# Node filter of a graph network: rows re-dealt to partitions, and its element-wise work moved between engines

### What does this kernel compute?

```python
def shifted_softplus(x):
    return jax.nn.softplus(x) - LOG2
...
agg = jax.ops.segment_sum(x_ij, idx_i, num_segments=n_atoms)
out = shifted_softplus(agg @ W_o1.T + b_o1)
out = out @ W_o2.T + b_o2
return out
...
x = x + _L1_gnn_ref(h, edge_attr_20, src, dst, edge_weight, ...)
```

### What was edited?

The rows of a step are dealt so that a partition holds four neighbouring rows (one run of four rows in memory) instead of one row of each of four tiles. VectorE, not ScalarE, copies the turned sums out of PSUM. GpSimd no longer adds the bias to the old rows: it adds the two halves of the softplus, which VectorE did. The bias b_o2 enters the second product's PSUM bank through one bf16 product with three rows (b_o2 split into three bf16 parts, prepared once). VectorE's max now comes before its addition, with -log 2 folded in. ScalarE writes 1/sqrt(degree) straight into the stored tile, in place of a VectorE copy. `z`, `soft`, `ssp` and `lnd` get four buffers; `degree` keeps two, and `count` keeps its text. The order of stages changes on VectorE and ScalarE.

```diff
@@ in load_constants, at the end of VectorE's program
+            whole, v, link = k.B["L1_gnn_b_o2"][0:3, :], nc.vector, Chain(dve, s_third, None)
+            dve.wait_ge(s_const, 6)
+            link(v.memset(k.ones3[:, :], 1.0))
+            link(v.tensor_copy(part[:, 0, :], whole))
...
+            link(v.scalar_tensor_tensor(k.bias3[:, :], part[:, 2, :], k.ident[0:3, 2:3], rest3[:, 1, :], ALU.mult, ALU.add))
@@ in filter_nodes
+    z, soft, ssp = (sb(n, [P, 4, T, P]) for n in ("z", "soft", "ssp"))
+    degree, lnd = sb("degree", [P, 2, T]), sb("lnd", [P, 4, T])
...
+        n = rest if isinstance(i, int) and i == STEPS - 1 else T * P
+        on_chip = tile[0:n // T, s, :, 0:width]
+        dram = rows[bass.ds(i * T * P, n), 0:width].rearrange("(p t) w -> p t w", t=T)
+        sp.dma_start(*((dram, on_chip) if store else (on_chip, dram))).then_inc(sem, 16)
...
         @block.gpsimd
-            def add_bias(i, s):
-                take(pool, s_x[s], 32 if isinstance(i, int) and i == STEPS - 1 else 16)
-                pool.tensor_tensor(x[:, s, :, :], x[:, s, :, :], k.B["L1_gnn_b_o2"].unsqueeze(1).to_broadcast([P, T, D]), ALU.add).then_inc(s_biased, 1)
-            every_round(pool, ((0, add_bias),))
+            for i in range(STEPS):
+                s = i % 4
+                pool.wait_ge(s_act, i + 1)
+                pool.wait_ge(s_z, i + 1)
+                if i >= 4:
+                    pool.wait_ge(s_second, i - 3)
+                pool.tensor_tensor(ssp[:, s, :, :], z[:, s, :, :], soft[:, s, :, :], ALU.add).then_inc(s_ssp, 1)
         @block.vector
+            def copy_sums(i, s):
+                dve.wait_ge(s_turned, i + 1)
+                if known(i, 2):
+                    dve.wait_ge(s_first, i - 1)
+                v.tensor_copy(agg_t[:, s % 2, :, :], bank(k.ps_a, s)).then_inc(s_agg_t, 1)
+
             def positive(i, s):
                 dve.wait_ge(s_first, i + 1)
-                if known(i, 2):
-                    dve.wait_ge(s_ssp, i - 1)
-                v.tensor_scalar(flat(z[:, s % 2, :, :]), flat(bank(k.ps_b, s)), k.o1_bias[:, 0:1], 0.0, ALU.add, ALU.max).then_inc(s_z, 1)
-
-            def soften(i, s):
-                dve.wait_ge(s_act, i + 1)
-                dve.wait_ge(s_z, i + 1)
-                if known(i, 2):
-                    dve.wait_ge(s_second, i - 1)
-                v.scalar_tensor_tensor(ssp[:, s % 2, :, :], z[:, s % 2, :, :], -LOG2, soft[:, s % 2, :, :], ALU.add, ALU.add).then_inc(s_ssp, 1)
+                if known(i, 4):
+                    dve.wait_ge(s_ssp, i - 3)
+                v.tensor_scalar(flat(z[:, s, :, :]), flat(bank(k.ps_b, s)), floor[:, 0:1], lift[:, 0:1], ALU.max, ALU.add).then_inc(s_z, 1)
...
-                v.tensor_copy(y[:, s, :, AUX], inv_root[:, s, :])
                 v.tensor_tensor(y[:, s, :, 0:D], bank(k.ps_c, s), x[:, s, :, :], ALU.add).then_inc(s_out, 1)
...
-            every_round(dve, ((2, positive), (5, finish), (0, count), (3, soften)))
+            every_round(dve, ((1, copy_sums), (5, finish), (0, count), (2, positive)))
         @block.scalar
-            def copy_sums(i, s):
-                act.wait_ge(s_turned, i + 1)
-                if known(i, 2):
-                    act.wait_ge(s_first, i - 1)
-                sc.activation(agg_t[:, s % 2, :, :], bank(k.ps_a, s), ACT.Copy).then_inc(s_agg_t, 1)
...
             def log_degree(i, s):
                 act.wait_ge(s_degree, i + 1)
-                if known(i, 2):
-                    act.wait_ge(s_root, i - 1)
-                sc.activation(lnd[:, s % 2, :], degree[:, s % 2, :], ACT.Ln).then_inc(s_lnd, 1)
+                if known(i, 4):
+                    act.wait_ge(s_root, i - 3)
+                sc.activation(lnd[:, s, :], degree[:, s % 2, :], ACT.Ln).then_inc(s_lnd, 1)
...
-                sc.activation(inv_root[:, s, :], lnd[:, s % 2, :], ACT.Exp, scale=-0.5).then_inc(s_root, 1)
+                sc.activation(y[:, s, :, AUX], lnd[:, s, :], ACT.Exp, scale=-0.5).then_inc(s_root, 1)
...
-            every_round(act, ((1, copy_sums), (2, root), (1, log_degree), (2, soften)))
+            every_round(act, ((2, soften), (5, root), (1, log_degree)))
         @block.tensor
             def second(i, s):
-                pe.wait_ge(s_ssp, i + 1)
                 if known(i, 2):
                     pe.wait_ge(s_out, i - 1)
+                t.matmul(bank(k.ps_c, s), k.ones3[:, :], k.bias3[:, :].unsqueeze(1).to_broadcast([3, T, D]), start=True, stop=False, skip_group_check=True)
+                pe.wait_ge(s_ssp, i + 1)
                 for j in range(T):
-                    last = t.matmul(bank(k.ps_c, s)[:, j, :], ssp[:, s % 2, j, :], k.W["L1_gnn_W_o2"], start=True, stop=True)
+                    last = t.matmul(bank(k.ps_c, s)[:, j, :], ssp[:, s, j, :], k.W["L1_gnn_W_o2"], start=False, stop=(j == T - 1), skip_group_check=True)
```

More of the change, by code:

```diff
@@ L140, in load_constants @@
     k.o1_bias = k.sb("o1_bias", [P, 1])
+    k.ones3, k.bias3 = k.sb("ones3", [3, P], BF16), k.sb("bias3", [3, D], BF16)
     k.conv_bias, parts = k.sb("conv_bias", [P, 1]), k.own("conv_bias_parts", [P, 2])
     k.raw = k.own("raw", [P, len(mats), P])
+    part, rest3 = k.own("part", [3, 3, D], BF16), k.own("rest3", [3, 3, D])
+    s_third = k.sem("s_third")
     s_const, s_load, s_pe, s_sum = k.sem("s_const"), k.sem("s_load"), k.sem("s_pe"), k.sem("s_sum")
@@ L201, in _ @@
             dve.wait_ge(s_sum, n_mats + 4)
+            whole, v, link = k.B["L1_gnn_b_o2"][0:3, :], nc.vector, Chain(dve, s_third, None)
+            dve.wait_ge(s_const, 6)
+            link(v.memset(k.ones3[:, :], 1.0))
+            link(v.tensor_copy(part[:, 0, :], whole))
+            link(v.tensor_tensor(rest3[:, 0, :], whole, part[:, 0, :], ALU.subtract))
+            link(v.tensor_copy(part[:, 1, :], rest3[:, 0, :]))
+            link(v.tensor_tensor(rest3[:, 1, :], rest3[:, 0, :], part[:, 1, :], ALU.subtract))
+            link(v.tensor_copy(part[:, 2, :], rest3[:, 1, :]))
+            link(v.tensor_scalar(rest3[:, 0, :], part[:, 0, :], k.ident[0:3, 0:1], None, ALU.mult))
+            link(v.scalar_tensor_tensor(rest3[:, 1, :], part[:, 1, :], k.ident[0:3, 1:2], rest3[:, 0, :], ALU.mult, ALU.add))
+            link(v.scalar_tensor_tensor(k.bias3[:, :], part[:, 2, :], k.ident[0:3, 2:3], rest3[:, 1, :], ALU.mult, ALU.add))
 def zero_rows(sp, k, table, sem):
@@ L822, in filter_nodes @@
     agg, x, y = sb("agg", [P, 4, T, W]), sb("x", [P, 4, T, D]), sb("y", [P, 4, T, W])
-    agg_t, z, soft, ssp = (sb(n, [P, 2, T, P]) for n in ("agg_t", "z", "soft", "ssp"))
-    degree, lnd, inv_root = sb("degree", [P, 2, T]), sb("lnd", [P, 2, T]), sb("inv_root", [P, 4, T])
+    agg_t = sb("agg_t", [P, 2, T, P])
+    z, soft, ssp = (sb(n, [P, 4, T, P]) for n in ("z", "soft", "ssp"))
+    floor, lift = sb("floor", [P, 1]), sb("lift", [P, 1])
+    degree, lnd = sb("degree", [P, 2, T]), sb("lnd", [P, 4, T])
     s_agg, s_x = [k.sem(f"{name}_agg{s}") for s in range(4)], [k.sem(f"{name}_x{s}") for s in range(4)]
     s_stored = [k.sem(f"{name}_stored{s}") for s in range(4)]
-    (s_turned, s_agg_t, s_first, s_z, s_soft, s_act, s_ssp, s_second, s_biased, s_out, s_degree, s_lnd, s_root, s_pad) = (
+    (s_turned, s_agg_t, s_first, s_z, s_soft, s_act, s_ssp, s_second, s_out, s_degree, s_lnd, s_root, s_pad) = (
         k.sem(f"{name}_{n}") for n in (
-            "turned", "agg_t", "first", "z", "soft", "act", "ssp", "second", "biased", "out", "degree", "lnd", "root", "pad"))
+            "turned", "agg_t", "first", "z", "soft", "act", "ssp", "second", "out", "degree", "lnd", "root", "pad"))
     rest = N - (STEPS - 1) * T * P
+    assert rest % T == 0
     def bank(ps, s):
@@ L846, in uses @@
     def uses(i, s, slots):
-        return (i - s % slots) * (16 // slots) + 16 + (16 if isinstance(i, int) and i == STEPS - 1 else 0)
+        return (i - s % slots) * (16 // slots) + 16
     def every_round(eng, stages):
@@ L889, in store @@
                 sp.wait_ge(s_out, i + 1)
+                sp.wait_ge(s_root, i + 1)
                 move(sp, y, s, out, i, s_stored[s], W, store=True)
@@ L912, in count @@
                 v.tensor_scalar(degree[:, s % 2, :], agg[:, s, :, AUX], 1.0, 1.0, ALU.add, ALU.max).then_inc(s_degree, 1)
+            def copy_sums(i, s):
[3 more added lines that the diff above has]
+                v.tensor_copy(agg_t[:, s % 2, :, :], bank(k.ps_a, s)).then_inc(s_agg_t, 1)
             def positive(i, s):
                 dve.wait_ge(s_first, i + 1)
-                if known(i, 2):
-                    dve.wait_ge(s_ssp, i - 1)
-                v.tensor_scalar(flat(z[:, s % 2, :, :]), flat(bank(k.ps_b, s)), k.o1_bias[:, 0:1], 0.0, ALU.add, ALU.max).then_inc(s_z, 1)
-            def soften(i, s):
-                dve.wait_ge(s_act, i + 1)
-                dve.wait_ge(s_z, i + 1)
-                if known(i, 2):
-                    dve.wait_ge(s_second, i - 1)
```

(38 more changed lines are left out.)

### Where does the old version spend its time?

How to read it: one execution, slowest core, us unless ns; L and a number is a source line. 1 busy time by engine, 2 the same in 40 slices (tenths; PEclk the granted TensorE clock), 3 DMA queues, 4 the chain that set the end, 5 groups by cost and what they waited for, 6 DMA issues and landing times. The chain is left out here.

```text
span 4801.0 us, 125663 instructions
## 1 busy us (share of the span) xinstructions
PE 4167.0 (87%) x28688; PEld 3586.0 (75%) x28689; DVE 3813.0 (79%) x12382; ACT 3061.4 (64%) x8460; POOL 3213.8 (67%) x3407
## 2 busy tenths in 40 slices
PE   2899999799999957777778775999969999969998
PEld 1899999799999945666666654666658888858887
DVE  4899999465666657777777774999969999968887
ACT  0899999543333335555555553999955555559887
POOL 1777776377777747777777774444478888657774
PEclk9899999899999967777776776999979999989999
DMA  1687777598898834444444444999948888879997
GB/s 57 190 247 244 244 246 244 164 269 253 258 266 259 261 80 69 70 70 69 69 70 70 70 68 98 302 299 298 299 121 197 194 196 197 191 176 254 252 251 198
DMA packets 1528946, 891.62 MB, mean 186 GB/s; under 512 B 142413, under 2 KB 1472368, under 8 KB 1528792
## 3 DMA queue, kind: packets, MB, share of 16 engines
q1 hardware_dynamic: 1409623, 733.23, 54.8%
q0 software_dynamic: 119168, 156.70, 18.9%
HBM read 538.09 MB, written 351.47 MB: 185 GB/s over the span
## 5 line engine op out<-in xcount | busy, mean ns | idle before, releaser
L1251 DVE TENSOR_TENSOR select<-lane,place 128x1024 f32<-128x1024 f32 x784 | 955.2, 1219 | 23.0 <-PEq L118 15.0
L619 POOL DMA_INDIRECT sums<-summed,sidx x392 | 617.1, 1574 | 285.6 <-DMA sums<-summed,sidx 223.0
L1324 POOL DMA_INDIRECT stage<-x,src_col x392 | 445.3, 1136 | 279.4 <-issue 141.0
L1754 POOL DMA_INDIRECT stage<-table,src_col x392 | 496.1, 1266 | 100.3 <-issue 75.5
L1594 POOL DMA_INDIRECT stage<-table,src_col x392 | 397.3, 1013 | 152.8 <-issue 145.8
L1962 POOL DMA_INDIRECT stage<-table,src_col x392 | 399.8, 1020 | 130.8 <-issue 126.2
L1483 PE MATMUL ps_c<-ring,select 128*128 x3136 | 479.8, 276 | 0.0
L1692 PE MATMUL ps_c<-ring,select 128*128 x3136 | 478.8, 275 | 0.0
L735 ACT ACTIVATE h<-rows,shift,rstd 128x128 f32<-128x128 f32 x392 | 171.8, 485 | 470.0 <-DVE shift L651 470.0
L1915 PEld LDWEIGHTS ps_c<-ring,select 128*128 128x128 f32 x3136 | 382.5, 192 | 95.2 <-issue 95.2
L2026 PEld LDWEIGHTS ps_c<-ring,select 128*128 128x128 f32 x3136 | 382.7, 192 | 94.5 <-issue 94.5
(11 more groups left out here) (235 smaller groups left out, 12184.3 us busy)
## 6 DMA issues: line engine op xcount, KB each, us to landing
table<-y SPq DMA_DIRECT2D x390, 264.0 KB, 4.8
node_x<-table SPq DMA_DIRECT2D x390, 264.0 KB, 3.9
table<-y SPq DMA_DIRECT2D x390, 256.0 KB, 3.2
sums<-zeros SPq DMA_DIRECT2D x195, 264.0 KB
agg<-sums SPq DMA_DIRECT2D x195, 264.0 KB, 5.1
node_x<-x SPq DMA_DIRECT2D x195, 256.0 KB, 3.0
node_x<-table SPq DMA_DIRECT2D x195, 256.0 KB
res<-x SPq DMA_DIRECT2D x195, 256.0 KB
```

Source lines behind the costliest of these rows:

```text
L619: pool.indirect_dma_start(out=sums, out_offset=bass.IndirectOffsetOnAxis(ap=sidx[:, s, q:q + 1], axis=0), in_=summed[:, s, q, :], in_offse ...
L1251: return v.tensor_tensor(select[:, slot, :, :], k.lane[:, :].unsqueeze(1).to_broadcast([P, T * B, P]), k.place[:, bass.ds(i * T * B, T * B ...
L1324: pool.indirect_dma_start(out=stage[:, s, q, :], out_offset=None, in_=table, in_offset=bass.IndirectOffsetOnAxis(ap=k.src_col[:, e * B + q ...
L1754: pool.indirect_dma_start(out=stage[:, s, q, :], out_offset=None, in_=table, in_offset=bass.IndirectOffsetOnAxis(ap=k.src_col[:, e * B + q ...
```

### How fast was the old version?

| what | value |
|---|---|
| median of 3 runs | 4807.11 us (4799.17 to 4810.56) |
| the profiled execution, its time | 4802.77 us |
| the profiled execution, its span | 4801.0 us |
| mean granted TensorE clock over the span | 0.902 of full speed |
| stretch 3200 to 3300 us: PE (TensorE) busy | 91.98 us, clock 1.00 |
| same stretch: DVE (VectorE) busy | 96.56 us |
| same stretch: ACT (ScalarE) busy | 95.37 us |
| same stretch: POOL (GpSimd) busy | 47.42 us |
| same stretch: moved by DMA | 298 GB/s |
| TensorE `second` L1000, 3000 to 3400 us | 171.2 us busy, 26.8 us idle ahead of it, 24.9 us of that ended by ssp L925 |

### What happened to the run time?

Slower: a run takes 6.2% more time than it did.

The changed kernel took 5099.56 us (5094.46 to 5108.52, 4 runs) against 4804.34 us of the kernel before on the same chip. The ratio is 1.0616 (95% interval 1.0601 to 1.063): 295 us slower.

The account below looks back on a forecast made before the run. A loop across VectorE and ScalarE was to bound the node filter at 3.2 us a round, 0.53 us more than before: 104 us over 196 rounds, plus perhaps 2 us for bias preparation, giving 4912 us (range 4888 to 4950 us).

Parts of the forecast that it names:

- The bound moves off VectorE and ScalarE: Node filter: by busy time alone both fall to about 2.1 us a round, and TensorE, busy 2.49 us, would bound.
- the ring: Node filter: z, three softplus functions, root, logarithm, count and next z follow each other once a round, 3.2 us, nothing overlapped.
- The loop: Node filter: count r waits for the logarithm of step r-2, issued behind a softplus needing z; 3.2 us a round.
- The sum of the loop, 3.2 us a round: Node filter: 2.85 us, plus 0.29, plus up to 0.16, less about 0.1 for overlap; 0.53 us more than before.
- start of z to the end of the third function: Node filter, VectorE's z through ScalarE's three softplus functions: 2.85 us of each round, from the timeline before the change.
- to the start of the count (root, logarithm, less 0.1 for overlap): Node filter, ScalarE: root and logarithm add 0.29 us a round; back-to-back instructions overlap by about 0.1 us.
- start of the count to the next z: Node filter, VectorE: the degree count, ahead of the next z, adds up to 0.16 us a round.
- The 2 us put down for the preparation of the bias: Preparing the bias for the second product's PSUM bank: perhaps 2 us added to the kernel.
- The longer runs in the transfers gain nothing: Node filter loads: longer memory runs save no time, since no engine there waits for loads.
- The way to the other side: Node filter: logarithm gets through ahead of softplus, TensorE bounds at 2.6 us a round, 4792 us; faster given chance 0.07.
- A lower TensorE clock: TensorE: new gaps might lower its clock and put the time above 4912 us; no size or separate chance given.

### Why was the prediction wrong in its size?

The forecast was slower, 4912 us, for a loop across VectorE and ScalarE; the kernel took 5099.56 us, above the range of 4888 to 4950 us.

The main cause of the measured outcome is the order of stages that the change gave to VectorE and ScalarE. On ScalarE the logarithm of the degree stands behind the softplus; the degree count on VectorE, which has two buffers, waits for that logarithm and stands ahead of z (VectorE's half of the softplus); and ScalarE's softplus waits for z. So z, three softplus functions, root, logarithm and count ran one after the other once a round. With the two orders altered and nothing else, the kernel took 1.0009 (0.9996 to 1.0021) of the time of before, where the change took 1.0616.

**The bound moves off VectorE and ScalarE: right, but not reached.** The prediction said that by busy time alone VectorE and ScalarE would fall to about 2.1 us a round and TensorE would bound. With both orders altered TensorE does, busy for 300.00 of 300 us. VectorE and ScalarE are then busy for 2.08 and 2.26 us a round; the prediction's own subtractions give 1.9 and 2.0 us and not 2.1. In the change the ring kept TensorE at 71.31 of 100 us.

**The loop: right.** The prediction named the ring and the wait that closes it. Putting root and logarithm ahead of the softplus, and nothing else, cut the filter from 817.2 to 639.3 us; leaving the order and giving the degree four buffers cut it to 639.4 us.

**The sum of the loop, 3.2 us a round: wrong, measured 4.18 us.** Three terms, from the timeline of the changed kernel:

| term | predicted, us | measured, us |
|---|---|---|
| start of z to the end of the third function | 2.85 | 2.89 |
| to the start of the count (root, logarithm, less 0.1 for overlap) | 0.19 | 0.50 |
| start of the count to the next z | 0.16 | 0.79 |

The difference of 0.98 us, times 196 rounds, is 192 us, about the 188 us by which the forecast was low: 123 us from the third term, 61 us from the second, 8 us from the first. Either of the two larger ones alone would have put the kernel above the range. (3.2 less 2.68 us is 0.52 us and not the 0.53 us written, about 102 us for 104 us. The 2 us put down for the preparation of the bias no run shows: the filter's first product came 1.1 us later than before, and from run to run its start moves between 2938 and 2966 us.)

The step that failed is "the count adds up to 0.16 us", the third term. It priced the count at what it took before, at a moment when GpSimd stood idle. The change sets GpSimd's softplus addition off at the end of the third function (it starts at 3308.19 us), 0.42 us ahead of the count, and the count then lasts until the addition is over: 0.87 us, its end (3309.48 us) within 0.02 us of the addition's. With the degree put into PSUM, and all else as in the change, the count ran during the addition in 0.17 us and a round took 3.49 us, with the loop still closed. The Trainium skill's page "SBUF — State Buffer", section "Who interferes with whom", says that VectorE and GpSimd share a pair of SBUF ports, that a `tensor_scalar` can run in a two-port mode that takes this pair, and that whichever of the two comes second is then blocked until the other's instruction is over. These traces agree, with 0.87 us against 0.17 us; the mode itself they do not show.

The sign was in the trace before the change: VectorE's copy of four elements a partition took 648 ns in the mean, and a count of the same shape 161 ns.

```profile
3203.43 1.28 POOL L900 TENSOR_TENSOR x<-x,bias 128x512 f32<-128x512 f32 x1 [1.61 <-POOLq L58]
...
3203.88 0.86 DVE L933 COPY y<-inv_root 128x4 f32<-128x4 f32 x1
...
3205.25 0.15 DVE L912 TENSOR_SCALAR degree<-agg 128x4 f32<-128x4 f32 x1
...
3205.80 1.33 POOL L900 TENSOR_TENSOR x<-x,bias 128x512 f32<-128x512 f32 x1 [1.09 <-POOLq L58]
...
3206.77 0.39 DVE L933 COPY y<-inv_root 128x4 f32<-128x4 f32 x1
```

Each copy started while GpSimd added the bias (L900) and ended 0.03 us after that addition, at 3204.74 and at 3207.16 us, so that one took 0.86 us and the next 0.39 us; the count fell between two additions. The prediction used the 648 ns as a gain and did not ask what had made the copy long.

The second term was short as well. The logarithm starts 0.28 us after the root and not 0.10 us: by the new program it waits for the root issued just ahead of it in the same round. That this wait is what makes the 0.28 us was not tried. From its end to the count pass another 0.11 us.

**The longer runs in the transfers gain nothing: right.** The median time for the sums to land fell from 5.1 to 2.8 us and 225,000 packets fewer were moved (1,303,882 for 1,528,946), but nothing waits for loads within the filter, before or after, and with both orders altered the time is that of before. The DMA share (the time of all packets, as a share of 16 engines' time) did fall with both orders altered, from 1.14 before to 0.91 at about the same rate (298 and 295 GB/s). No run took the longer runs back alone.

**The way to the other side, 2.6 us a round and 4792 us if the logarithm gets through ahead of the softplus: wrong as stated.** With that order alone a round took 3.26 us and the kernel 1.0242 of the time of before. Only with z moved to the front of VectorE's order as well did TensorE bound, and a round took 2.73 us (535.8 us in 196 rounds). The bias product starts 0.31 us ahead of the second product in that run and is not hidden; as an estimate from these two numbers, TensorE would have had about 2.4 us of work a round without it.

**What the prediction did not see:** a second loop, through TensorE's turn and VectorE's copy of the turned sums, 6.58 us in two rounds, behind the first. With the first open it held a round at 3.26 us in the mean. z moved to the front of VectorE's order, beside ScalarE's new order, freed it (639.3 to 535.8 us of the filter).

A lower TensorE clock, named as what could lie above the forecast, played no part: the clock was at 0.97 to 1.00 in each 100 us from 3000 to 3700 us.

### What carries over to other kernels?

When stages of in-order engines are put in another order, write down for each wait the round in which its releaser runs, and follow the waits and the orders until they come back to the start: the time round such a ring, divided by the rounds that it spans, is a floor that no engine's busy time shows. A buffer that is "two deep" can tie this round to the last one when an order puts its reader late. Here moving two short instructions ahead of long ones took 178 us off the filter, and moving z to the front of its engine's order as well took off another 103 us, with no buffer added. And when a tiny instruction's mean is far above that of others of its shape, ask what ran beside it before pricing it, above all where work is moved to GpSimd.

### What was not expected of the hardware?

A VectorE `tensor_scalar` on four elements a partition, from SBUF to SBUF, took 0.87 us beside a GpSimd addition of 1.27 us and 0.16 us away from it; with its output in PSUM it took 0.17 us beside it. A VectorE copy of four elements, from SBUF to SBUF, took 0.39 to 0.86 us before the change in the turns looked at, each time until GpSimd's addition was over.

In both kernels with four degree buffers, and in none of the others, the last pass took 562 to 567 us in place of 517 to 523 us, with a mean of 1131 to 1145 ns for a gather's issue on GpSimd in place of 1017 to 1031 ns. No edit touches that pass. Why it went so was not tried and stays open.
